# Projections halved bank by bank, a check in columns, six banks for the experts' second products, and the late steps laid out anew

### What is the reference?

```python
x = layernorm(x + attn0(x))   # 16 heads of 64, causal
#   q, k, v = x @ Wq, x @ Wk, x @ Wv
#   attn = softmax(q @ k.T / 8 + causal);  out = attn @ v @ Wo + bo
x = layernorm(x + ffn0(x))
#   h = relu(x @ ternary(W1).T + b1);  h @ ternary(W2).T + b2     (512 wide)
x = layernorm(x + attn1(x))
#   q, k, v quantised to 4 bits with a step and a zero point for each head,
#   softmax quantised to 8 bits;  quantised proj_w;  + proj_b
x = layernorm(x + ffn1(x))
#   score = softmax(x @ Wg + bg); idx = argmax, gate = max
#   pos = place of the token among those of its expert; keep = pos < 128
#   buf[idx, pos] = x            (16 experts, 128 places each)
#   y = relu(buf @ W1[e] + b1[e]) @ W2[e] + b2[e]
#   out = y[idx, pos] * gate, 0 where not kept
```

### Which lines change?

Five edits go together.

1. Projections by bank. `kq_high` and `v_high` copy 512 columns at a time, one bank each, and each copy raises `high_done`; `kq_low` and `v_low` start on the first bank when its copy is done. The two heads of a pair now lie side by side in one array (`values`), so that a copy of a bank of values serves both heads.
2. Later heads' weights later. The DMA of Wv is issued after ACT's first two copies of x, those of the rest of Wk and Wq after its first copy of a projection. The copies of these weights to f16 by ACT and POOL move behind units 3 and 7 (`REST_AT`).
3. The check in columns. The five rows of constants are turned into columns by five matmuls in the step `b1`, and the check works on two columns of 128 partitions; only two rows of 64 numbers come back through PE.
4. Experts. PE turns two banks of rows before the first `up` and the others between the first experts; `down` goes through six banks; ACT does an expert's root before the next relu but one; DVE normalises an expert before it adds the next.
5. The tables of the steps have new numbers.

```diff
+REST_AT = (3, 7)
+DOWN_BANKS = (6, 7, 0, 1, 2, 3)
...
-POOL_AT = ((308, 364), (317, 464), (416, 483), (435, 490))
+POOL_AT = ((311, 320), (357, 452), (420, 477), (458, 567))
...
             for f in range(FT):
                 last = pe.transpose(bank(fill)[:, f * EXPERTS:(f + 1) * EXPERTS], t.b1r[:, f * P:(f + 1) * P],
                                     m.ident[0:EXPERTS, 0:EXPERTS])
+            pe.wait_ge(t.rows_spread, 1)
+            for n, row in enumerate([t.aw_row[:, 0:P]] + [t.spread[:, n, :] for n in range(4)]):
+                c = FT * EXPERTS + n
+                last = pe.matmul(bank(fill)[:, c:c + 1], row, t.ones[0:1, 0:1], start=True, stop=True)
...
-            act.activation(m.kq_hi[:, :, c], m.buf[job.buf].rearrange("p (b n) -> p b n", b=2), ACT.Copy)\
-                .then_inc(high_done, 1)
+            for k in range(2):
+                act.activation(m.kq_hi[:, k, c], m.buf[job.buf][:, k * 512:(k + 1) * 512], ACT.Copy).then_inc(high_done, 1)
...
+            for k in range(2):
+                first = 8 * job.group + 4 * k
+                src = m.buf[job.buf][:, k * 512:(k + 1) * 512].rearrange("p (t h d) -> p h t d", h=2, d=HD)
+                act.activation(m.values[job.pair % 2][:, :, first:first + 4, HD:2 * HD], src, ACT.Copy).then_inc(high_done, 1)
...
-        act.dma_start(wraw[:, 2, :], ins["L0_attn_Wv"]).then_inc(rest_w[2], 16)
-        for w, n in enumerate(("L0_attn_Wk", "L0_attn_Wq")):
-            act.dma_start(wraw[:, w, P:HEADS * HD], ins[n][:, P:HEADS * HD]).then_inc(rest_w[w], 16)
...
         high(PLAN[-1][:cut])
+        act.dma_start(wraw[:, 2, :], ins["L0_attn_Wv"]).then_inc(rest_w[2], 16)
+        high(PLAN[-1][cut:cut + 1])
+        for w, n in enumerate(("L0_attn_Wk", "L0_attn_Wq")):
+            act.dma_start(wraw[:, w, P:HEADS * HD], ins[n][:, P:HEADS * HD]).then_inc(rest_w[w], 16)
+        high(PLAN[-1][cut + 1:-1])
...
         for i in range(NU):
             exponents(UNITS[i])
+            if i in REST_AT:
+                rest_high(REST_AT.index(i))
...
-            dve.wait_ge(high_done, job.place + 1)
-            dve.tensor_tensor(m.kq_lo[:, :, c], m.buf[job.buf].rearrange("p (b n) -> p b n", b=2), m.kq_hi[:, :, c],
-                              ALU.subtract).then_inc(free[job.buf], 1)
+            for k in range(2):
+                dve.wait_ge(high_done, 2 * job.place + k + 1)
+                last = dve.tensor_tensor(m.kq_lo[:, k, c], m.buf[job.buf][:, k * 512:(k + 1) * 512], m.kq_hi[:, k, c],
+                                         ALU.subtract)
+            last.then_inc(free[job.buf], 1)
...
+            c.step(dve.tensor_scalar(v, t.ext1[:], col(0), col(1), ALU.mult, ALU.add))
+            c.mark(dve.tensor_scalar(small[:, 5, :], small[:, 4, :], -128.0, None, ALU.is_ge))
+            c.step(dve.tensor_scalar(v, v, col(2), col(3), ALU.mult, ALU.add))
...
-            c.step(dve.tensor_tensor(v[:], src, aw, ALU.mult))
-            c.step(dve.tensor_tensor(v[:], v[:], row(0), ALU.add))
-            c.step(dve.tensor_tensor(v[:], v[:], row(1), ALU.mult))
...
         for e in range(EXPERTS):
+            if e < 3:
+                place_rows(e + 1)
+            if e > 1:
+                root(e - 2)
             act.wait_ge(up_full, e + 1)
             if e > 1:
                 act.wait_ge(down_full, e - 1)
...
             last.then_inc(up_done, 1)
-            if e > 1:
-                root(e - 2)
...
-            if e > 1:
-                pe.wait_ge(down_done, e - 1)
+            b = DOWN_BANKS[e % len(DOWN_BANKS)]
+            if e >= len(DOWN_BANKS):
+                pe.wait_ge(down_done, e - len(DOWN_BANKS) + 1)
+            elif b < 4:
+                pe.wait_ge(xe_placed, b + 1)
...
                 spread(e + 1)
-            add(e)
             if e > 0:
                 normal_rows(e - 1)
+            add(e)
```

116 lines of the change are left out of this document (59 added, 57 removed).

### What does the profiler show before the change?

How to read it: one execution, slowest core, us unless ns; L and a number is a source line. 1 busy time by engine, 2 the same in 40 slices (tenths; PEclk the granted TensorE clock), 3 DMA queues, 4 the chain that set the end, 5 groups by cost and what they waited for, 6 DMA issues and landing times.

```text
span 887.3 us, 26048 instructions
## 1 busy us (share of the span) xinstructions
PE 788.5 (89%) x10829; PEld 512.2 (58%) x10829; DVE 616.7 (70%) x1418; ACT 635.9 (72%) x869; POOL 640.9 (72%) x401
## 2 busy tenths in 40 slices
PE   5788999999999999999999999999999997877386
PEld 2344565556656565656565656566566764754186
DVE  4787768676777667766776666766758554776786
ACT  4355777878888888888878887889888686522254
POOL 5345777787988798878888888889888777531515
PEclk8799999999999999999999999999999998787689
DMA  5331143222122212311141114120415010080172
GB/s 160 72 49 34 35 94 63 57 65 61 26 54 61 58 25 56 79 38 39 42 97 31 32 38 102 26 49 20 103 35 111 19 15 2 2 263 1 43 211 89
DMA packets 86912, 54.53 MB, mean 61 GB/s; under 512 B 39796, under 2 KB 83192, under 8 KB 86662
## 3 DMA queue, kind: packets, MB, share of 16 engines
q1 hardware_dynamic: 85046, 49.79, 24.2%
q10 hardware_dynamic: 720, 1.57, 0.5%
q0 software_dynamic: 1024, 1.45, 0.5%
HBM read 15.47 MB, written 4.23 MB: 22 GB/s over the span
## 4 chain that ended last, share of the span: by engine, by line
PE 60%; DVE 23%; ACT 10%; issue 5%; DMA 1%; POOL 0%; SPq 0%; POOLq 0%; DVEq 0%; ACTq 0%
PE psum L783 12%; PE psum L786 10%; DVE part_max L1193 9%; PE psum L738 7%; PE psum L809 6%; PE psum L813 5%; PE psum L811 5%; ACT prob_hi L1052 3%; DVE kq L1175 3%; ACT prob L1055 3%; ACT kq L1022 2%; DVE turned L1241 2%; PE psum L2038 1%; ACT v L1034 1%; PE psum L2029 1%
## 5 line engine op out<-in xcount | busy, mean ns | idle before, releaser
L1509 POOL TENSOR_TENSOR prob_lo<-prob,prob_hi 128x1024 f16<-128x1024 f32 (+1 forms) x320 | 582.6, 1841 | 153.8 <-ACT prob L1055 124.8
L1193 DVE TENSOR_REDUCE part_max<-psum 128x2 f32<-128x1024 f32 (+1 forms) x320 | 333.2, 1059 | 87.0 <-PE psum L738 66.0
L1052 ACT ACTIVATE prob_hi<-psum 128x1024 f16<-128x1024 f32 (+1 forms) x320 | 288.7, 902 | 137.5 <-PE psum L786 133.3
L1055 ACT ACTIVATE prob<-psum 128x1024 f32<-128x1024 f32 (+1 forms) x320 | 288.3, 901 | 0.0
L783 PE MATMUL psum<-high 128*128 128x512 f16 (+3 forms) x640 | 225.7, 353 | 25.7 <-DVE part_max L1193 11.2
L809 PE MATMUL psum<-v,prob_hi 128*128 128x65 f16 x2176 | 233.9, 194 | 0.2 <-issue 0.2
L813 PE MATMUL psum<-v,prob_lo 128*128 128x65 f16 x2176 | 232.1, 195 | 0.0
L811 PE MATMUL psum<-v,prob_hi 128*128 128x64 f16 x2176 | 232.1, 192 | 0.0
L786 PE MATMUL psum<-mixed 65*128 65x512 f16 (+3 forms) x640 | 221.8, 351 | 0.0
L809 PEld LDWEIGHTS psum<-v,prob_hi 128*128 128x128 f16 x2176 | 200.3, 98 | 36.2 <-issue 16.9
L811 PEld LDWEIGHTS psum<-v,prob_hi 128*128 128x128 f16 x2176 | 201.4, 97 | 14.4 <-issue 0.6
(11 more groups left out here) (221 smaller groups left out, 924.3 us busy)
## 6 DMA issues: line engine op xcount, KB each, us to landing
high<-kq SPq DMA_DIRECT2D x128, 128.0 KB
mixed<-kq SPq DMA_DIRECT2D x64, 128.0 KB
ew<-in_L_ffn_W SPq DMA_DIRECT2D x32, 256.0 KB
expert_rows<-zero SPq DMA_DIRECT2D x1, 1040.0 KB, 7.7
xe<-expert_rows SPq DMA_DIRECT2D x4, 260.0 KB, 5.1
prob<-in_L_attn_x SPq DMA_DIRECT2D x4, 256.0 KB, 6.4
mixed<-shift SPq DMA_DIRECT2D x64, 1.0 KB
eb<-in_L_ffn_b SPq DMA_DIRECT2D x1, 1024.0 KB
```

Source lines behind the costliest of these rows:

```text
L1052: act.activation(m.prob_hi[i % HI_RING][:, 0:u.width], src, ACT.Exp, scale=EXP_SCALE)
L1055: act.activation(m.prob[i % PROB_RING][:, 0:u.width], src, ACT.Exp, scale=EXP_SCALE)\
L1193: last = dve.tensor_reduce(m.part_max[:, g % 2, :, r, c:c + 1], src[:, :, col:col + width], AX, ALU.max)
L1509: pool.tensor_tensor(m.prob_lo[i % LOW_RING][:, c], m.prob[i % PROB_RING][:, c], m.prob_hi[i % HI_RING][:, c], ALU.subtract).then_inc(low, 1)
```

### What were the times without the change?

| | |
|---|---|
| median of 3 runs | 887.6 us (886.25 to 890.05) |
| profiled execution | 889.11 us |
| its span in the profile | 887.3 us |
| PE busy | 788.5 us (89% of the span) |
| DVE, ACT, POOL busy | 616.7, 635.9, 640.9 us (70%, 72%, 72%) |
| mean granted clock of PE | 0.952 of 2.4 GHz |

### What was expected?

PE was taken to bound the attention, DVE the stretch from about 813 us to the check. Terms −1.0 − 1.2 − 4.2 − 1.5 − 2.6 = −10.5 gave 877 us; likeliest range 872.5 to 881, 8 in 10: 869 to 886.

### What happened to the run time?

The edit saved 0.89% of the run time.

The changed kernel took 883.65 us (median of 20 runs, 881.27 to 893.27), the kernel before 890.72 us (20 runs). The ratio is 0.9911, with a 95% interval of 0.9888 to 0.9934: some 8 us faster. It is taken over undisturbed executions of both, so it is not quite the ratio of the medians. The profiled execution took 881.88 us, its span is 880.1 us, 7.2 less than before.

The account below looks back on a forecast made before the run.

Parts of the forecast that it names:

- the start: First maxima: holding later weights back lets the constant `corner` land earlier; −1.0 us, bounds 0 and −2.2.
- waits for low halves: Sign, 100 to 700 us: PE's `kq` and `v` waits total 4 to 8 us instead of 11.8; maxima waits grow under 4.
- the first maxima: Sign at the kernel's start: the first maxima start at or before 11 us.
- the first `up` of the experts: Sign at the experts: it comes less than 2.5 us behind PE's restart.
- The halves: Attention projections: copying and subtracting by bank shortens PE's waits; −4.2 us from 100 to 700 us, −1.2 before.
- B: Rival, attention: removed `kq` waits come back as waits for maxima, halves do nothing; 882.5 us, chance 0.17.
- The steps up to the check: New step tables behind the attention: earlier group chains, partly eaten by PE's lower-level stretch; −1.5 us, bounds −6 and +2.5.
- The 4.53 us gap shrinks to about 1.3: PE's wait before group 1's `up`: moving `up` two units later shortens it; as a sign, under 2.5 us.
- Eaten: 2.7: PE's lower-level stretch before the last `down`: added transpose, count and five matmuls take 2.7 us of the gain.
- The check and the hand-over with the experts: Tail: faster check, earlier scatters and fetch, less turning before the first `up`; −2.6 us, bounds 0 and −4.
- C: Rival: PE stays at its lower level through the experts, 3.6 us each instead of 1.79; up to 905.6 us, chance 0.06.
- A: Rival: the body gains but the lower-level stretch and tail give it back; 886 us, chance 0.17.

Follow-up runs that it names:

- the halves alone: The kernel before with only the first edit (projections copied and subtracted bank by bank), everything else as before: ratio 0.9924 (0.9893 to 0.9954).

### Why was the prediction right, and where its steps were not?

The time lies in the range of 8 in 10 (869 to 886 us), and the sign and the size of the gain (−1.2% forecast, −0.9% measured) were right. It lies above the forecast's own range (872.5 to 881), which was counted from a median of 887.6 us in 3 runs where 20 gave 890.72. Of its terms one was right, the start; the others were off in both directions and made up for each other, so that it is in part luck that the total came out.

Of the signs that the prediction named, three came: waits for low halves of 5.1 us with no more waits for maxima, group 3's second half 7.2 us earlier, and a check of 4.6 us. Three did not: the first maxima started at 11.18 us, the gap before group 1's `up` was 5.53 us, and the first `up` of the experts came 2.60 us behind PE's restart.

- **The start, −1.0.** 1.2 to 1.4 by taking it back, in one execution.
- **The halves, −5.4 in all.** The mechanism was right and the size was not: the halves alone brought 2.0 by unit 24 and 7.6 from there to unit 288. The chain was well worked out (the direct sum was 7.0), and then I took a bit more than half of it, as "some returns at once" to the waits for maxima. Those did not grow (13.6 us before, 12.3 after). ACT and DVE had 35 and 58 us of idle time in 200, and a wait of PE that went was gone; the discount had no row behind it. B falls with it.
- **The steps up to the check, −1.5: +4.7 measured.** "The 4.53 us gap shrinks to about 1.3" failed. The two units are worth 3.05 us, near the 3.2 forecast, but POOL's `second` had been moved by three units in the same table, and what it makes in place of that holds DVE's four instructions for 4.4 us. The prediction has POOL's later `second` only in its upper bound, as a wait that stops PE; in the sum it stands at nothing. So up to group 2's second half 1.1 us were lost, where 4.2 were to be gained. That this mark came at 773.35, as the sum of the terms would have it (784.20 less 10.6), is luck: the attention had given 11.9 instead of 6.4. "Eaten: 2.7" was 3.7, of which 2.0 are the step `b1`. Its five matmuls were priced as five of the eight rows of `gate` (1.1 us), but each of them stands in the trace as two passes, and the ten took 2.3 us: the bound of 2.2 for two passes that do not overlap was the right end. Not all of the +4.7 is the tables': with the halves alone, all steps as before, this stretch was 1.4 us longer already, and with the old tables 2.6.
- **The check and the hand-over with the experts, −2.6: 0.0 between two executions, and open.** The verdict came 2.9 us sooner behind the normalisation (3.4 forecast): the check itself took 4.6 us instead of 6.8, and the order of the steps before it gave 0.6 of the 1.05. (The terms given for the check add up to 4.2, not 4.4, and the parts of this step to −2.5. No row showed the round trips of 0.5 us; DVE waited 0.68 us for PE and 0.28 for ACT.) But the rest was read wrongly. I held the first `up` to be bound by the landing of the rows. It also hangs on DVE, through ACT's roots, and DVE pauses 3.9 to 5.3 us from the verdict to its next instruction in every run, and a second time (1.5 to 3.1 us) in every profiled execution but that of before. The prediction had the first pause as the fetch alone and no term for the second. From the verdict to the last scatter the fourteen profiled executions took 43.9 to 49.6 us; without their two pauses they took 39.2 to 41.9. So the table compares an execution of before with 4.7 us of pauses to one of the changed kernel with 5.9, and with the halves alone, where the code behind the attention is that of before, they came to 8.1. Without the pauses, the stretch from group 3's second normalisation to the last scatter is 1.2 us shorter in the changed kernel than before, and 3.4 shorter than with the halves alone. How long the pauses are on the average of either kernel is not known.
- **C** appeared in small: PE's first `up` products ran at the lower level (840.86, eight in 2.07 us). PE had rested for 10.51 us, and the granted clock was 0.50 from its restart (838.26) to 844 us and 1.00 from 846; before, it was 0.50 for the sixteen transposes (845.58 to 849) and 0.94 from 849 to 851, so that the first `up` took 1.16 us. From the first `up` to the start of the last `down` it took 31.4 us instead of 29.1. That is not the lower level alone, since eight transposes now stand in this stretch: with the old experts' part in the changed kernel it took 29.8, with the halves alone, where PE stood 4.03 us between the transposes and the first `up`, 31.2. So the lower level cost 0.7 to 2.1 us where it can be told apart, and not 28. From the fourth expert on one follows the other in 1.79 us, with two banks (once 1.89) and with six, so that the six banks have no share in it.
- **A** described what happened behind the attention: the sooner starts are spent in the lower-level stretch, in which PE now worked from 783.9 to about 804 us and before from 795.2 to about 812. But A had the halves too small as well.

### What carries over to other kernels?

A wait of the engine that sets the pace, with a named row, counted in full here, where the engines behind it had slack; the discount belonged on what lies behind the bound stage. When a table moves one engine's step, look at what the other engine of a pair that shares SBUF does in that time, not only at who waits for whom. And work that nobody needs soon (here five small matmuls) belongs behind the stretch in which its engine is the bound and slow. Where a stretch holds pauses that differ from one execution to the next, one trace against one does not price a change in it.

### What did the runs show of the hardware?

An instruction of DVE with two operands in SBUF (128 x 128 f32, 0.348 us) took up to 2.21 us while POOL ran subtractions on SBUF, the longest about as long as one of those (1.8 to 2.1 us), and 0.35 when POOL was still:

```profile
L1346 DVE SCALAR_TENSOR_TENSOR x<-r,rstd,pb_b x16: 344/348/2211, 721.2 to 810.7; 128x128 f32<-128x128 f32 x16
```

The four of group 0 ended at 721.84, 723.98, 725.87 and 726.79 us, each 0.14 or 0.15 us behind the end of one of POOL's (721.70, 723.83, 725.72, 726.64).

The Trainium skill, "SBUF — State Buffer", section "SBUF: two separate sides", says that DVE with two SBUF inputs and a GpSimd instruction that reads SBUF exclude each other for the whole of an instruction. The runs agree: 5.57 and 4.9 us for four with POOL at work, 1.40 with POOL in the way of the first alone, 1.14 without. With the 4.4 us that this cost, the prediction's gap of 1.3 becomes 5.7; 5.53 was measured.

Behind the verdict, at which the engines branch, DVE stood 3.9 to 5.3 us in all runs with no releaser but "issue". The Trainium skill, "Runtime: NRT & Kernel Launch", section "Instruction fetch mechanics", says that a branch to code that is not loaded waits for a transfer of it. The runs show the pause and a few packets of the instruction queues in that time (2 before, 5 in the two pauses of the changed kernel), not that the one causes the other; the second pause amid the statistics (0 before, 1.5 to 3.1 us in the others, 1.53 and 2.26 in two executions of one and the same kernel) was not tested and stays open.
